# Three more tiles with one table fetched row by row from two queues, an earlier bound of the second weights, and another order of the rows

**Profiler page.** How to read it: one execution, slowest core, us unless ns; L and a number is a source line. 1 busy time by engine, 2 the same in 40 slices (tenths; PEclk the granted TensorE clock), 3 DMA queues, 4 the chain that set the end, 5 groups by cost and what they waited for, 6 DMA issues and landing times.

```text
span 682.3 us, 23115 instructions
## 1 busy us (share of the span) xinstructions
PE 627.5 (92%) x9410; PEld 564.4 (83%) x9410; DVE 483.4 (71%) x1363; ACT 305.8 (45%) x516; POOL 425.6 (62%) x435
## 2 busy tenths in 40 slices
PE   0059898999999999999999999999899999999998
PEld 0039897999999999999999999999899985544446
DVE  6779375777486558747674975687277788989986
ACT  0068463436533742554465256525443544543431
POOL 6777777777777777777777777777774000223350
PEclk9998998999999999999999999999999999999997
DMA  8973544454545545354545454545432058757800
GB/s 282 400 220 38 110 71 109 68 111 71 111 71 112 90 92 142 38 141 71 112 72 111 72 110 70 113 71 114 71 43 54 34 184 339 292 184 288 339 32 3
DMA packets 27022, 86.24 MB, mean 126 GB/s; under 512 B 11057, under 2 KB 11492, under 8 KB 22436
## 3 DMA queue, kind: packets, MB, share of 16 engines
q1 hardware_dynamic: 13732, 65.75, 25.0%
q0 software_dynamic: 13184, 19.01, 25.0%
HBM read 59.37 MB, written 25.35 MB: 124 GB/s over the span
## 4 chain that ended last, share of the span: by engine, by line
PE 39%; POOL 35%; issue 12%; DVE 9%; ACT 2%; DMA 2%; SPq 0%; DVEq 0%; ACTq 0%
POOL nat L490 35%; PE acc L1281 9%; PE acc L1282 8%; PE acc L1283 8%; PE tp L1304 2%; PE yb L1349 2%; DMA nat<-table,index 2%; PE tp L1281 1%; PE tp L1283 1%; PE tp L1282 1%; DVE arena L1111 1%; DVE nat L1111 1%; DVE w_raw L1111 1%; DVE spread L949 1%; PE side L1312 1%
## 5 line engine op out<-in xcount | busy, mean ns | idle before, releaser
L490 POOL DMA_INDIRECT nat<-table,index x412 | 391.9, 951 | 127.9 <-issue 125.0
L1281 PE MATMUL acc<-xT_sb,arena 128*128 128x128 f16 x2304 | 405.9, 220 | 4.6 <-ACT arena L550 2.4
L1283 PE MATMUL acc<-xT_sb,arena 128*128 128x128 f16 x2304 | 406.0, 220 | 0.0
L1282 PE MATMUL acc<-xT_sb,arena 128*128 128x128 f16 x2304 | 406.0, 220 | 0.0
L1281 PEld LDWEIGHTS acc<-xT_sb,arena 128*128 128x128 f16 x2304 | 228.9, 99 | 6.1 <-DVE arena L834 3.7
L1282 PEld LDWEIGHTS acc<-xT_sb,arena 128*128 128x128 f16 x2304 | 226.3, 98 | 1.9
L1283 PEld LDWEIGHTS acc<-xT_sb,arena 128*128 128x128 f16 x2304 | 226.4, 98 | 0.0
L895 DVE SCALAR_TENSOR_TENSOR yb<-spread,vec_sb,yb 128x256 f32<-128x256 f32 x304 | 127.0, 484 | 23.1 <-PE yb L1349 20.0
L550 ACT ACTIVATE arena<-acc,vec_sb,iv_h 128x128 f32<-128x128 f32 x128 | 57.7, 456 | 179.1 <-PE acc L1361 175.4
L498 POOL TENSOR_TENSOR arena<-arena 128x512 f16<-128x512 f32 x16 | 26.3, 1645 | 111.6 <-ACT arena L690 111.6
L826 DVE SCALAR_TENSOR_TENSOR xT_sb<-tp,sc_x,xT_sb 128x512 f16<-128x512 f32 (+1 forms) x77 | 54.3, 723 | 36.4 <-ACT xT_sb L536 34.9
(11 more groups left out here) (305 smaller groups left out, 859.1 us busy)
## 6 DMA issues: line engine op xcount, KB each, us to landing
x_spill<-nat SPq DMA_DIRECT2D x12, 1176.5 KB, 5.4
arena<-w1t SPq DMA_DIRECT2D x4, 2048.0 KB, 17.8
nat<-table SPq DMA_DIRECT2D x512, 0.4 KB
h_spill<-arena SPq DMA_DIRECT2D x16, 512.0 KB
nat<-table,index POOLq DMA_INDIRECT x412, 3.5
arena<-h_spill SPq DMA_DIRECT2D x3, 2048.0 KB, 8.4
w_raw<-x_spill SPq DMA_DIRECT2D x4, 1176.5 KB, 5.6
nat<-x_spill SPq DMA_DIRECT2D x4, 1176.5 KB, 5.2
```

Of the source, the lines that this page charges most:

```text
L490: nc.gpsimd.indirect_dma_start(nat[:, s, f * E:(f + 1) * E], None, table_rows, bass.IndirectOffsetOnAxis(ap=index[:, t, f:f + 1], axis=0), ...
L1281: mm(out, w(0), x(0), start=first, stop=False)
L1282: mm(out, w(0), x(1), start=False, stop=False)
L1283: return mm(out, w(1), x(0), start=False, stop=last)
```

**Old kernel.**

| what | value |
|---|---|
| time, median of 3 runs | 685.05 us (684.8 to 685.27) |
| profiled execution: time, span | 684.4 us, 682.3 us |
| PE (TensorE matmul) busy | 627.5 us, 92% |
| POOL (GpSimd) busy | 425.6 us, 62% |
| DVE (VectorE) busy | 483.4 us, 71% |
| ACT (ScalarE) busy | 305.8 us, 45% |
| gathers, L490 | 412, busy 391.9 us, idle ahead of them 127.9 us |
| chain that ended last | PE 39%, POOL 35%, issue 12%, DVE 9% |

**Task.**

```python
def _bn(x, g, b):
    return (x - mean(x, 0)) * rsqrt(var(x, 0) + 1e-05) * g + b
emb = emb_tables[arange(26)[None, :], categorical_input]
x = concatenate([emb.reshape(2048, -1), numerical_input], axis=1)   # 2048 x 2353
h = _bn(relu(x @ w1.T + b1), g1, be1)                               # 1024
h = _bn(relu(h @ w2.T + b2), g2, be2)                               # 512
h = h @ w3.T + b3                                                   # 256
xc = x
for i in range(3):
    xc = xc * (xc @ cross_alphas[i])[:, None] + cross_bias[i] + xc
return sigmoid(_bn(concatenate([xc, h], axis=1), bn_g, bn_b) @ wf.T + bf)
```

**Patch.** Tiles 5, 9 and 13 also get their last table by one-row transfers, 48 rows from SyncE and 80 from ScalarE, four after each relu of the tiles before. The reduction that finds the largest second weights moves ahead of `tile_scale(1)`; the product for the shift stays in tile 1. Tile t now holds the rows 16 p + t (p is the partition) instead of 128 t + p, so that the result is stored from its own layout, without the transpose at the end.

```diff
-    ROW_TILES = range(3, TILES, 4)
+    SP_TILES, BOTH_TILES = range(3, TILES, 4), range(5, TILES, 4)
+    ROW_TILES = (*SP_TILES, *BOTH_TILES)
     LOADS = 16
+    SP_ROWS, ACT_ROWS = 3 * LOADS, 4
...
-                sp.dma_start(nat[:, s, NT * E:D], num[t * PT:(t + 1) * PT, :]).then_inc(s_num[s], 16)
+                sp.dma_start(nat[:, s, NT * E:D], num_rows[:, t, :]).then_inc(s_num[s], 16)
...
-                u = next((u for u in ROW_TILES if 0 < u - t <= 3), None)
-                if u is None or LOADS * (3 * (t + 3 - u) + place) >= PT:
+                u = next((u for u in SP_TILES if 0 < u - t <= 3), None)
+                if u is not None and LOADS * (3 * (t + 3 - u) + place) < PT:
+                    i = LOADS * (3 * (t + 3 - u) + place)
+                elif t + 2 in BOTH_TILES and LOADS * place < SP_ROWS:
+                    u, i = t + 2, LOADS * place
+                else:
                     return
...
+            def few_rows(t, m):
+                u = next((u for u in BOTH_TILES if 0 < u - t <= 3), None)
+                if u is None:
+                    return
+                i = SP_ROWS + ACT_ROWS * (M1 * (t + 3 - u) + m)
+                if i >= PT:
+                    return
+                if i == SP_ROWS:
+                    if u < SLOTS:
+                        act.wait_ge(s_rowix, 1)
+                    else:
+                        act.wait_ge(s_yfill, turned(u - SLOTS))
+                _, at_rows = nc.values_load_multi_w_load_instructions(
+                    row_index[u:u + 1, i:i + ACT_ROWS], engines=[mybir.EngineType.Activation], min_val=(NT - 1) * V,
+                    max_val=NT * V - 1, skip_runtime_bounds_check_because="VectorE has clamped them")
+                for r, row in enumerate(at_rows):
+                    act.dma_start(nat[i + r:i + r + 1, u % SLOTS, (NT - 1) * E:NT * E],
+                                  table_rows[bass.ds(row, 1), :]).then_inc(s_rows[u % SLOTS], 16)
...
-                relu_h1(t, range(2))
+                for m in range(2):
+                    relu_h1(t, [m])
+                    few_rows(t, m)
...
                 relu_h1(t, [2])
+                few_rows(t, 2)
...
-            act.wait_ge(s_zT, 1)
-            nc.scalar.activation(zT, side[0:TILES, 0:PT], ACT.Sigmoid).then_inc(s_zo, 1)
+            act.wait_ge(s_z, 1)
+            nc.scalar.activation(z4[:, :], z1[:, :], ACT.Sigmoid).then_inc(s_zo, 1)
...
                 v.tensor_reduce(part2[:, 0:1], gw1[:, :], AX.X, ALU.add, apply_absolute_value=True)
+            def second_shift():
...
+            second_weights()
             tile_scale(1)
...
                     if t == 1:
-                        second_weights()
+                        second_shift()
...
-            pe.wait_ge(s_z, 1)
-            nc.tensor.transpose(side[0:TILES, 0:PT], z4[:, :], ident).then_inc(s_zT, 1)
...
-        "cat": np.ascontiguousarray(cat.reshape(-1, P, nt).transpose(1, 0, 2)),
+        "cat": np.ascontiguousarray(cat.reshape(P, -1, nt)),
```

More of the change, by code:

```diff
@@ L37, in wide_cross_mlp @@
     SLOTS = 6
-    ROW_TILES = range(3, TILES, 4)
+    SP_TILES, BOTH_TILES = range(3, TILES, 4), range(5, TILES, 4)
+    ROW_TILES = (*SP_TILES, *BOTH_TILES)
     LOADS = 16
+    SP_ROWS, ACT_ROWS = 3 * LOADS, 4
+    assert SP_ROWS + 20 * ACT_ROWS == PT
     assert min(ROW_TILES) >= 2
@@ L55, in wide_cross_mlp @@
     assert M1 * PT == 2 * NB and TB * M1 * PT <= 2 * DP
+    num_rows = num.rearrange("(p t) c -> p t c", p=PT)
     table_rows = table.rearrange("a b c -> (a b) c")
@@ L213, in wide_cross_mlp @@
         z1, z2, z3, z4 = (sb(f"z{n}", [PT, TILES]) for n in "1234")
-        zT = spread[0:TILES, 0, 0, 0:PT]
         warm = sb("warm", [PT, 1])
@@ L295, in wide_cross_mlp @@
         s_u, s_up = sem("s_u"), sem("s_up")
-        s_z, s_zT, s_zo, s_out = sem("s_z"), sem("s_zT"), sem("s_zo"), sem("s_out")
+        s_z, s_zo, s_out = sem("s_z"), sem("s_zo"), sem("s_out")
         block = ctx.enter_context(nc.Block())
@@ L371, in numerical @@
                 s = t % SLOTS
-                sp.dma_start(nat[:, s, NT * E:D], num[t * PT:(t + 1) * PT, :]).then_inc(s_num[s], 16)
+                sp.dma_start(nat[:, s, NT * E:D], num_rows[:, t, :]).then_inc(s_num[s], 16)
             def single_rows(t, place):
-                u = next((u for u in ROW_TILES if 0 < u - t <= 3), None)
-                if u is None or LOADS * (3 * (t + 3 - u) + place) >= PT:
+                u = next((u for u in SP_TILES if 0 < u - t <= 3), None)
[4 more added lines that the diff above has]
+                else:
                     return
-                i = LOADS * (3 * (t + 3 - u) + place)
                 if i == 0:
@@ L474, in _ @@
             sp.wait_ge(s_zo, 1)
-            sp.dma_start(out.rearrange("(t p) o -> t (p o)", p=PT), zT).then_inc(s_out, 16)
+            sp.dma_start(out.rearrange("(p t) o -> p (t o)", p=PT), z4[:, :]).then_inc(s_out, 16)
             sp.wait_ge(s_out, 16)
@@ L630, in _ @@
                 relu_h1(t, [3])
+                few_rows(t, 3)
                 if t % 2:
@@ L633, in _ @@
                 relu_h1(t, [4])
+                few_rows(t, 4)
                 if t < TILES - 1:
@@ L636, in _ @@
                     relu_h1(t, [5])
+                    few_rows(t, 5)
                 if t % 2:
@@ L643, in _ @@
                     relu_h1(t, [6])
+                    few_rows(t, 6)
                     for g in range(2):
@@ L646, in _ @@
                     relu_h1(t, [7])
+                    few_rows(t, 7)
             def upper_w2(k):
@@ L1268, in _ @@
             link(v.reduce_sum(z1[:, :], tiny[:, ZH:ZH + 3 * TILES].rearrange("p (t i) -> p t i", i=3), axis=AX.X))
-            v.tensor_tensor(z4[:, :], z1[:, :], z3[:, :], ALU.add).then_inc(s_z, 1)
+            v.tensor_tensor(z1[:, :], z1[:, :], z3[:, :], ALU.add).then_inc(s_z, 1)
         @block.tensor
@@ L1599 @@
         "w1t": weights(L0_rec_w1, twins=True), "w2t": weights(L0_rec_w2), "w3t": weights(L0_rec_w3),
-        "catl": np.ascontiguousarray(cat[:, nt - 1].reshape(-1, P)),
+        "catl": np.ascontiguousarray(cat[:, nt - 1].reshape(P, -1).T),
         "w3n": np.ascontiguousarray(np.asarray(L0_rec_w3).reshape(-1, P, L0_rec_w3.shape[1]).transpose(1, 0, 2)),
```

**Predicted.** TensorE and GpSimd's gathers were taken to run close together, with GpSimd allowing a gain of about 4 us: 685.05 - 4.0 - 0.4 = 680.7 us, and 1.5 us net for ScalarE's issuing gives 682.2 us, range 679.8 to 694.

**After the run.** New time over old: 1.0051, so slower.

The changed kernel takes 688.44 us, the kernel before 684.92 us beside it: a ratio of 1.0051, with a 95% interval from 1.0036 to 1.0065, slower by 3.5 us. The profiled execution took 688.28 us, with a span of 686.5 us against 682.3 us before, 4.2 us more.

The account below looks back on a forecast made before the run.

Parts of the forecast that it names:

- The gains: Whole kernel: about 4 us that GpSimd's fewer gathers allow, plus some 0.4 us at the end.
- the price of ScalarE's issuing: ScalarE, row transfers: about 15 us a tile, most hidden; late scalings at tile borders cost 1.5 us net.
- What a group costs ScalarE: ScalarE: four rows with index reads cost about 1.8 us, from SyncE's 0.46 us each, eight times a tile.
- ScalarE waits for TensorE 175 us in all: ScalarE: its 175.4 us of waits for TensorE, with transfers issued during activations, should hide most of the issuing.
- The way to the slower side that I named: Odd tiles: issue without overlap needs 33 us of ScalarE in 31; some 6 us lost per stretch, 694 us; slower 0.32.
- the 8.5 us that TensorE could gain: TensorE alone: 3.4 us gather waits, 3.2 us tile 1 wait and 1.9 us clock loss; GpSimd allows about 4.
- Its 3.2 us wait: Tile 1: TensorE's product with the shift waits 3.2 us for VectorE; moving 4.4 us of VectorE's work should remove it.
- The gathers did set the bound: GpSimd: gathers about 1.22 us apart; three fewer save 3.7 us by the last tile, limiting the gain to about 4.
- my sum without that price: Whole kernel: 685.05 - 4.0 - 0.4 = 680.7 us, before adding 1.5 us for ScalarE.
- 0.4 us for the transpose: End of the kernel: a transpose and its hand-over go, saving some 0.4 us by estimate.

**Why the prediction was wrong.**

**The main cause.** Issuing single rows takes ScalarE's time in the order of its program: a group of four with its index reads holds up the next relu by 1.85 us, and there are 20 groups in each of the three stretches, tiles 2 to 4, 6 to 8 and 10 to 12. In the profile 68.0 us of ScalarE's idle time end with nothing on record but its own issuing, against 3.7 us before. The three stretches became 4.0, 4.0 and 3.5 us longer, 11.5 us in all, more than the 8.7 us that the change saved elsewhere. With ScalarE's 80 transfers a tile replaced by one, the kernel took 680.04 us, 8.4 us less than the change (688.44 us) and 4.6 us less than the kernel before (684.61 us in that comparison). That one transfer lands other rows than those asked for, so this run measures the price and is no kernel to use. With the first two groups of each tile moved behind two copies of ScalarE, the kernel took 686.90 us, but tile 2, with as many single rows, took 32.23 us as before the change (33.27 us with the change): their traffic is not what costs.

**The step that failed.** I forecast 682.2 us, faster, from 679.8 to 694 us; the time lies within these bounds, but slower. The gains were put at 4.4 us and the price of ScalarE's issuing at 1.5 us net, since transfers may be issued while an activation runs and ScalarE waits for TensorE 175 us in all. What a group costs ScalarE was right, 1.8 us against 1.85; that most of it hides was wrong. Under the long activations it does: in tile 3, 1.55 us of issue from 166.96 us lie inside a scaling that runs from 166.28 to 168.54 us. But most relus run 0.46 us, and the relus, scalings and copies behind a group cannot start before it is issued: in tile 4 a scaling came 4.7 us after the first relu instead of 1.35 us. The term was mis-sized: the run with one transfer puts it at 8.4 us, of which 1.8 us by the profiles lie ahead of the stretches with single rows. The 11.5 us of the stretches are more, since waits for gathers come back where that price is gone. The sum of ScalarE's waits was no measure of slack: it comes in pieces between relus, and a group pushed out of one piece delays the next relu, VectorE's blocks or the scaled tile. The way to the slower side that I named, late banks and scaled tiles with 6 us lost in each stretch and 694 us, had the right kind of loss and too much of it: 4.0, 4.0 and 3.5 us were measured. Its 694 us comes out as 685.05 - 8.5 - 0.4 + 18, with the 8.5 us that TensorE could gain if no gather held it; with 11.5 us in place of 18 it gives 687.7 us, close to the 688.44 us measured, as no gather held TensorE after the change.

**What was right.** The reduction ahead of tile 1 filled a wait of VectorE: tile 1 fell from 36.6 to 31.6 us. Its 3.2 us wait went, and with it the stretch behind it at half the clock (granted clock 0.50 from 111 to 113 us before). The gathers did set the bound: with the earlier reduction and the other row order alone the kernel took 684.46 us, no difference, since TensorE lost the time again to gathers, 5.4 us of waits instead of 2.1 us between 76 and 600 us and a granted clock of 0.95 in tile 13. So the reduction's gain needs fewer gathers. With both, and without ScalarE's single rows, the time was 680.04 us, where my sum without that price gave 680.7 us. The end, where I put 0.4 us for the transpose, came 0.5 us shorter by the profile.

**What an issue costs.** A row of 360 bytes takes ScalarE's queue 0.39 us to issue (1.55 us for four), and 0.46 us with its index read (1.85 us for four), on an engine whose relu takes 0.46 us. The Trainium skill, "DMA: Bandwidth & Descriptors", section "Issuing engines are not separate DMA queues", says that starting transfers from several engines saves only the sequencer's time to start them, "which is usually small relative to the DMA itself". No run here shows how long the transfer of one such row takes; beside ScalarE's relus the time to start it was not small.

**What stays open.** The profile after reached the scale of tile 1 later by 1.4 us. Between 44 and 60 us its granted clock was 0.79, against 0.89 before, and 0.89 too in the run with one transfer in place of 80. It was 0.79 also in the run without the three tiles, so ScalarE's rows do not explain it; what lengthened that stretch was not tried. How a group's time splits between reads and issue was not tried either, nor the smaller number of gathers without the earlier reduction, nor a kernel that lands the right rows without ScalarE's issuing.

**What to carry to other kernels.**

Count a transfer's issue as work of the engine that issues it, at the place where it stands in its program, and ask which engine waits for the next instruction there; an engine that is 45% busy by the profile may have no room between two deadlines. Where two resources run close together, relieving one alone can show nothing: the earlier reduction was worth 0 us by itself, and with three gathers fewer as well, and ScalarE's single rows left out, the kernel was 4.6 us faster. When moving the blocking work only changes who waits, as it did here for a gain of 1.5 us, look for fewer issues and not for another place for them.

**What the runs showed that I had not expected.**

ScalarE issues as SyncE does, about 0.39 us a row against 0.40 (6.44 us for 16 rows), and does so beside a running activation, but what follows in its program waits for the issue, 1.85 us at a relu. After the change TensorE lost its late waits for gathers altogether, not because three of 412 gathers were gone but because ScalarE made it late: with the three gone and ScalarE's rows as one transfer, it waited for gathers again, 2.6 us in four places.
